# A graph layer with a ternary feed-forward: the rows x + (x - mean) * rstd made by GpSimd between gathers

## The diff under test

GpSimd makes the rows x * (1 + rstd) - mean * rstd with a `tensor_scalar` in place of ScalarE's `activation`. The rows of block b - 1 are made after the third of the six loads of block b, those of the last block after all gathers. GpSimd waits for the scales (`v_scl`) once before its first gather.

```diff
             overflow()
+            pool.wait_ge(v_scl, 1)
             for b in range(BLOCKS):
                 pool.wait_ge(ld_idx[b % 2], 16 * (b // 2 + 1))
                 for load in range(LOADS):
 
                     after(pool, p_used, (b - 1) * LOADS + load + 1 if b else 0)
                     gather_load(idx[:, b % 2], load, gathered[load])
+                    if load == 2 and b:
+                        residual(b - 1)
+            residual(BLOCKS - 1)
...
+            def residual(b):                       # GpSimd
+
+                pool.wait_ge(ld_own[b % HSR], 32 * (b // HSR + 1))
+                pool.tensor_scalar(hsx[:, b % HSR, D:], hsx[:, b % HSR, D:], rstd1[:, b:b + 1], nmr[:, b:b + 1],
+                                   ALU.mult, ALU.add).then_inc(pool_xx, 1)
...
-            def residual(b):                       # ScalarE
-
-                act.wait_ge(ld_own[b % HSR], 32 * (b // HSR + 1))
-                act.activation(hsx[:, b % HSR, D:], hsx[:, b % HSR, D:], ACT.Identity, bias=nmr[:, b:b + 1],
-                               scale=rstd1[:, b:b + 1]).then_inc(a_xx, 1)
...
-                    if k == 4 and t < BLOCKS:
-                        residual(t)
...
-                    dve.wait_ge(a_xx, b + 1)
+                    dve.wait_ge(pool_xx, b + 1)
```

More of the change, by code:

```diff
@@ L348, in build @@
         st_bias = sem("st_bias")
-        pool_c, pool_w, pool_rng, pool_max, pool_tern = (
-            sem(n) for n in ("pool_c", "pool_w", "pool_rng", "pool_max", "pool_tern"))
+        pool_c, pool_w, pool_rng, pool_max, pool_tern, pool_xx = (
+            sem(n) for n in ("pool_c", "pool_w", "pool_rng", "pool_max", "pool_tern", "pool_xx"))
         v_pro, v_stat, v_wmax, v_osc, v_ylo = (
@@ L370, in build @@
             sem(n) for n in ("p_used", "p_deg", "p_t1", "p_sd", "p_own", "p_ff", "p_t4"))
-        a_xx, a_neg, a_x1s, a_hi1, a_scaled, a_silu, a_hi, a_dn = (
-            sem(n) for n in ("a_xx", "a_neg", "a_x1s", "a_hi1", "a_scaled", "a_silu", "a_hi", "a_dn"))
+        a_neg, a_x1s, a_hi1, a_scaled, a_silu, a_hi, a_dn = (
+            sem(n) for n in ("a_neg", "a_x1s", "a_hi1", "a_scaled", "a_silu", "a_hi", "a_dn"))
         v_scaled, v_h, v_hlo, v_out = (sem(n) for n in ("v_scaled", "v_h", "v_hlo", "v_out"))
```

## What the kernel has to compute

```python
def layernorm(v):                      # no gain, no bias
    return (v - mean(v)) / sqrt(var(v) + 1e-5)

xn = layernorm(x)
agg = segment_sum(xn[src], dst)
h = xn @ W_self + b_self + (agg / max(deg, 1)[:, None]) @ W_neigh
h = layernorm(h) * gamma + beta
h = where(h >= 0, h, alpha * h)
x1 = x + (h + xn)                      # x + xn = x + (x - mean) * rstd
z = layernorm(x1)
hidden = silu(z @ ternary(w_gate).T) * (z @ ternary(w_up).T)      # 1408 wide
out = x1 + hidden @ ternary(w_down).T
```

## Baseline

| | |
|---|---|
| time, median of 3 (lowest to highest) | 1594.8 us (1593.8 to 1594.86) |
| profiled execution: own time, span | 1592.83 us, 1591.0 us |
| TensorE (PE) busy | 1519.2 us, 95% of the span |
| ScalarE (ACT) busy | 1163.8 us, 73% |
| VectorE (DVE) busy | 1070.1 us, 67% |
| GpSimd (POOL) busy | 937.3 us, 59% |
| chain that ended last | PE 81%, issue 7%, DVE 3%, POOL 3%, ACT 3%, DMA 2% |

### Its profile

One profiled execution on the slowest core, in us unless ns is written; L12 is line 12 of the kernel. 1 busy time (PEld: TensorE's weight loads), 2 busy tenths in 40 slices (PEclk: granted clock), 3 DMA queues, 4 the chain that ended last, 5 costly groups with the idle time before them and its releaser, 6 DMA issues.

```text
span 1591.0 us, 22114 instructions
## 1 busy us (share of the span) xinstructions
PE 1519.2 (95%) x6749; PEld 793.8 (50%) x6750; DVE 1070.1 (67%) x2322; ACT 1163.8 (73%) x2021; POOL 937.3 (59%) x936
## 2 busy tenths in 40 slices
PE   6889998999999999999999999999999999999897
PEld 3444544455555555555555555555555555554343
DVE  7898952455867576665775756757757576665775
ACT  3444540012788888888888888888889999998786
POOL 2222217766777777777766677777777777771000
PEclk9999999999999999999999999999999999999999
DMA  7746329988777777777777777777777777772000
GB/s 286 257 170 223 135 74 316 306 285 266 238 243 235 229 244 243 234 219 226 234 231 236 217 221 232 230 230 222 227 220 232 229 231 222 226 238 73 20 27 26
DMA packets 139123, 336.23 MB, mean 211 GB/s; under 512 B 33722, under 2 KB 33722, under 8 KB 138994
## 3 DMA queue, kind: packets, MB, share of 16 engines
q0 software_dynamic: 70560, 231.27, 48.6%
q1 hardware_dynamic: 68444, 103.54, 18.9%
HBM read 295.79 MB, written 39.62 MB: 211 GB/s over the span
## 4 chain that ended last, share of the span: by engine, by line
PE 81%; issue 7%; DVE 3%; POOL 3%; ACT 3%; DMA 2%; SPq 0%; POOLq 0%; DVEq 0%; ACTq 0%
PE f_ps L865 21%; PE f_ps L866 21%; PE agg_ps L778 11%; PE agg_ps L780 11%; PE f_ps L694 9%; PE own_ps L694 5%; POOL rows L646 2%; ACT f_ps L958 1%; PE tr_ps L825 1%; PE tr_ps L810 1%; POOL hsx L627 1%; DMA xnt_rows<-work 1%; PE tr_ps L690 0%; DVE work L1292 0%; DMA xj<-xnt_rows 0%
## 5 line engine op out<-in xcount | busy, mean ns | idle before, releaser
L646 POOL DMA_INDIRECT rows<-node_table,idx x882 | 886.5, 1005 | 336.3 <-issue 266.8
L958 ACT ACTIVATE f_ps<-f_ps,ratio 128x512 f32<-128x512 f32 (+1 forms) x1305 | 776.3, 667 | 118.9 <-PE f_ps L866 113.8
L865 PE MATMUL f_ps<-x1T,tern 128*128 128x512 f16 (+1 forms) x1144 | 415.2, 367 | 11.4 <-DVE x1T L1324 3.7
L866 PE MATMUL f_ps<-x1T,tern 128*128 128x512 f16 (+1 forms) x1144 | 414.8, 367 | 0.0
L778 PE MATMUL agg_ps<-rows,hot 128*128 128x512 f16 x846 | 323.8, 383 | 6.4 <-DMA rows<-node_table,idx 4.4
L780 PE MATMUL agg_ps<-rows,hot 128*128 128x512 f16 x846 | 321.5, 380 | 0.0
L1311 DVE SCALAR_TENSOR_TENSOR acc<-f_ps,scl,acc 128x512 f32<-128x512 f32 (+1 forms) x143 | 102.7, 718 | 188.0 <-PE f_ps L866 156.9
L865 PE MATMUL f_ps<-hT,tern 128*128 128x512 f16 (+1 forms) x572 | 208.5, 368 | 1.7 <-ACT f_ps L958 1.2
L866 PE MATMUL f_ps<-hT,tern 128*128 128x512 f16 (+1 forms) x572 | 208.5, 368 | 0.0
L866 PEld LDWEIGHTS f_ps<-x1T,tern 128*128 128x128 f16 x1144 | 112.2, 98 | 135.0 <-issue 22.4
L865 PEld LDWEIGHTS f_ps<-x1T,tern 128*128 128x128 f16 x1144 | 112.1, 98 | 133.7 <-issue 14.9
(11 more groups left out here) (176 smaller groups left out, 1708.5 us busy)
## 6 DMA issues: line engine op xcount, KB each, us to landing
rows<-node_table,idx POOLq DMA_INDIRECT x882, 4.0
hsx<-own_rows SPq DMA_DIRECT2D x49, 256.0 KB, 3.9
hsx<-in_x SPq DMA_DIRECT2D x48, 256.0 KB, 5.0
out_nodes<-work SPq DMA_DIRECT2D x48, 256.0 KB, 3.7
node_table<-work SPq DMA_DIRECT2D x30, 256.0 KB, 2.1
xnt_rows<-work SPq DMA_DIRECT2D x26, 256.0 KB, 3.5
xj<-xnt_rows SPq DMA_DIRECT2D x26, 256.0 KB, 4.3
acc<-own_rows SPq DMA_DIRECT2D x23, 256.0 KB, 5.6
```

Source lines behind the costliest of these rows:

```text
L646: pool.indirect_dma_start(out=rows[:, j, :], out_offset=None, in_=table[:, :], in_offset=bass.IndirectOffsetOnAxis(ap=of[:, j:j + 1], axis ...
L865: pe.matmul(to, lhs, parts[0], start=g == 0, stop=False, skip_group_check=True)
L866: pe.matmul(to, lhs, parts[1], start=False, stop=True, skip_group_check=True).then_inc(p_ff, 1)
L958: act.activation(ps, ps, ACT.Copy, scale=ratio[:, w if up else 2, j:j + 1]).then_inc(a_scaled, 1)
```

## Forecast, written ahead of the run

The prediction took TensorE's stream of feed-forward and gather-sum products to set the end. From 1594.8 us it took 1.5 us for ScalarE's side and added 0 for GpSimd: about 1593.3 us, range 1588 to 1599 us.

## On the chip

New time over old: 1.0020, so close to no change.

The changed kernel takes 1595.58 us (median of 35 runs), the kernel before 1591.87 us (median of 35 runs, of which the three ahead of the prediction are a part). The two medians differ by 3.7 us (0.23%); the ratio formed over the runs is 1.0020, with a 95% interval of 1.0012 to 1.0027: the change makes the kernel slower, by 2 to 4 us. The profiled execution happens to be a quick one, 1590.83 us with a span of 1589.0 us, so the two profiled spans can't be compared as they stand; what follows compares stretches inside them.

What follows compares the result with a forecast made beforehand.

Steps and rivals of the forecast that it cites:

- Nothing to win from ScalarE: From 260 to 1460 us TensorE waits 2.5 us for ScalarE, the most this side can give; 1 to 2 us counted.
- The cost for GpSimd: 49 new operations on GpSimd, each 1.0 us plus 0.3 us of issue, 64 us in all, against 69.5 us of waits.
- counter-case: Operation costing GpSimd 2.6 us overruns its slack by 59 us, less 17 us lead: near 1637 us; slower by over 0.2%: 0.20.
- about 17 us of lead: Loads refill buffers one block (about 24.5 us) before reading; three 1.25 us gathers and a 3.9 us landing leave this.
- the 10 us: Cost to GpSimd of 8 blocks' new operations from 400 to 600 us, where it waits only 1.7 us for TensorE.
- The mean of the slack: GpSimd waits 69.5 us for freed rows, 1.4 us for each of 49 blocks, so the work just fits on average.

## Looking back

### Why the prediction was wrong

**What happened.** The change made the kernel 0.20% slower (0.12 to 0.27%), 1595.58 against 1591.87 us. The main cause is that GpSimd, which issues the gathers, runs out of its lead over TensorE at blocks 7 to 13, and TensorE then waits for rows: in the profiled executions TensorE takes 148.7 us in place of 146.5 us from block 8 to 14 and waits 2.5 us for rows there, where it had waited for none. The main loop from block 14 on became 0.7 us shorter. (From block 5 to 14 the loss is 3.4 us, but 1.2 us of it come before block 8, without a wait for rows. Where the rest of the 3.7 us between the medians comes from isn't shown.) With GpSimd making the rows of all blocks but 5 to 13 the kernel took 1.0002 (0.9988 to 1.0016) of the time before, and with GpSimd making only those of blocks 14 to 48 0.9992 (0.9976 to 1.0007). Forty other small operations on GpSimd cost 11 us at blocks 6 to 13 and nothing at blocks 30 to 37.

**The time itself.** The forecast was 1593.3 us, 1.5 us below the 1594.8 us of three runs. The 35 runs of the kernel before have a median of 1591.87 us, 2.9 us lower than those three, so the measured 1595.58 us came within 2.3 us of the forecast by luck: as a change, -1.5 us was forecast and +3.7 us measured.

**Nothing to win from ScalarE: right.** The forecast said that TensorE hardly waits for ScalarE and that at most 1 to 2 us can come from taking 40 us of work off it. The stretch behind block 14 became 0.7 us shorter in the changed kernel and in both others that only split the rows otherwise and leave the late ones to GpSimd.

**The cost for GpSimd: too high in the one place, missing in the other.** The forecast took 1.3 us for one operation. It takes 773 ns in the median and 903 ns in the mean, starts right behind a gather without the usual 0.30 us, and pushes the next gather back by 0.81 us in the mean, less than forecast. But at blocks 7 to 13 GpSimd's time for a block rose by 1.7 us, from 23.2 to 24.9 us. Half of it are longer gathers: the new work moved them against VectorE's 1.36 us comparison, and a gather that starts 0.1 us into it takes 2.07 us in place of 0.95 us. What the 18 gathers of a block take beyond 18 times their median rose from 0.67 to 1.53 us; with the comparison cut short in these blocks it was 0.77 us. The forecast had named shared access with VectorE only in its counter-case, as something that would slow the new operation; it didn't count that the gathers would be slowed.

**The step that failed: "leave about 17 us of lead. This lead takes up the 10 us."** The forecast put the cost of the stretch without slack at nothing, because a lead of 17 us would take it up. The 17 us were worked out from the mean block of 24.5 us less three gathers and the landing, as if the lead were there in every stretch. At blocks 3 to 5 and from 14 on there is something of this kind: the shortest time from a gather's end to its use is 14 to 19 us in each of these blocks, about 3 us of it landing. At blocks 6 and 7 TensorE's sums end only 17.7 and 21.6 us after one another while GpSimd needs 23 us or more a block, so the kernel before already uses up most of it: the time from a gather's end to its use falls to 7.6 us at block 7 and 8.8 us at block 10. (The landing of 3.9 us counts from the gather's start; from its end it is about 3.0 us.) The true reserve was 5 to 6 us, and by block 10 GpSimd's additional time had taken 5.9 us: the distance was 2.9 us there in place of 8.8 us, and TensorE waited. The forecast did see that the stretch from 400 to 600 us has no slack (GpSimd waits only 1.7 us there), and charged 10 us against a lead that it had not read at that place.

**The counter-case, 1637 us: wrong in size, right in kind.** It needed an operation that costs GpSimd 2.6 us in all blocks; the slowest of the 49 took 1.32 us. The kernel got slower by the same mechanism, but only in the one stretch where the slack was already gone, and by 2 to 4 us.

**The mean of the slack.** GpSimd's 69.5 us of waits fell to 20.4 us, so on average the work fitted, as forecast. The average says nothing about blocks 7 to 13, where the waits were near zero before the change.

### What to carry to other kernels

In this kernel the queue of transfers that runs ahead of its user has a lead that changes from block to block. Before work is put on the engine that issues them, read the lead at its lowest point, as the time from the end of the issue to the first use less the landing, and not from the mean period. Here 0.8 us of new work a block was free where the distance was 15 us, and cost time where it was 8 us. A job that can be done by either of two engines can be split by block: each engine takes it where it has slack.

### What the runs showed of the hardware

- GpSimd's multiply-and-add of 128x512 f32 with two per-partition scalars takes 773 ns (765 to 1322), less than its two-input operation on f16 of the same length, 1154 ns. 13 of the 49 take 917 to 1322 ns, all of them beside an operation of VectorE with two operands in SBUF, and the mean is 903 ns. No reload or change of mode was seen between it and the gathers: 0.03 us before it, 0.17 us before the next gather.
- An indirect gather is held by VectorE's f16 comparison of two SBUF operands. In the whole kernel before, 33 of the 51 gathers that mainly meet it are longer than 1.05 us, 25.4 us of the 53 us by which the longer gathers exceed the median. With the comparison cut to one of 128 columns at blocks 7 to 13, the excess there fell from 1.53 to 0.77 us a block. Whether a gather is held is a matter of less than 0.1 us: 0.95 us with a start 0.04 us after the comparison, 2.07 us with a start 0.10 us after it.
- TensorE's clock: each profiled execution has one stretch of 3.4 us at a granted clock of 0.5 (1.2 GHz) between 384 and 433 us, after waits of TensorE: 1.49 and 0.31 us in the kernel before, 1.95 us right before it in the changed one. Its place changes by 48 us between kernels.
- From block 8 to 14 the four kernels without additional work on GpSimd there take 146.52 us, alike to 0.01 us. Behind block 14 the profiled executions are mostly alike to 0.1 us over 800 us of main loop, 842.5 or 842.6 us in three kernels with ScalarE making the late rows and 841.8 us in three with GpSimd (843.3 us in the one that enters this part with its lead gone, 842.1 us in the one with short comparisons), while the first gather starts anywhere between 236.4 and 241.5 us. Differences of 1 us between two single executions can be read from such stretches, but not from the spans and not from a stretch in which the clock changes.
